# Layer 2's features in two groups, tile 0's attention core and half the shared expert before the expert loop, and other loads of the score stacks

**Trace summary.** How to read it: one execution, slowest core, us unless ns; L and a number is a source line. 1 busy time by engine, 2 the same in 40 slices (tenths; PEclk the granted TensorE clock), 3 DMA queues, 4 the chain that set the end, 5 groups by cost and what they waited for, 6 DMA issues and landing times.

```text
span 508.4 us, 8188 instructions
## 1 busy us (share of the span) xinstructions
PE 408.6 (80%) x2664; PEld 265.5 (52%) x2664; DVE 304.9 (60%) x747; ACT 186.3 (37%) x449; POOL 182.8 (36%) x241
## 2 busy tenths in 40 slices
PE   2894789869999999938998977786548079999993
PEld 2752347646666775525665744543324056666752
DVE  4649655913334663535896845527643649999834
ACT  1142330013333323615644665622112356656310
POOL 1317400100000000425645465500074059898474
PEclk9997987969999999869999999999577669999998
DMA  8982767503543221771912042000022015555464
GB/s 293 422 367 102 173 143 153 126 18 113 152 133 94 84 84 62 133 143 50 355 37 79 22 139 69 7 0 2 0 103 104 10 34 142 146 147 138 95 193 134
DMA packets 53697, 61.02 MB, mean 120 GB/s; under 512 B 21504, under 2 KB 49409, under 8 KB 52897
## 3 DMA queue, kind: packets, MB, share of 16 engines
q1 hardware_dynamic: 49577, 51.26, 34.6%
q0 software_dynamic: 3072, 8.39, 5.0%
q10 hardware_dynamic: 1008, 0.85, 0.6%
HBM read 39.45 MB, written 20.84 MB: 119 GB/s over the span
## 4 chain that ended last, share of the span: by engine, by line
PE 56%; DVE 17%; DMA 8%; ACT 6%; issue 4%; SPq 4%; POOL 3%; ACTq 1%; POOLq 0%; DVEq 0%
PE ps L1486 14%; PE ps L1412 5%; PE ps L1501 5%; PE ps L1585 4%; PE ps L1493 4%; DMA keys<-k_parts 4%; PE ps L1568 3%; POOL stack L588 3%; PE ps L1435 3%; PE ps L1448 3%; PE ps L1535 3%; PE ps L1537 2%; SPq L437 2%; PE ps L1479 2%; DVE sil L1066 2%
## 5 line engine op out<-in xcount | busy, mean ns | idle before, releaser
L1486 PE MATMUL ps<-wreg,xgT 128*128 x256 | 82.0, 445 | 16.8 <-ACT xgT L794 16.8
L607 POOL TENSOR_SCALAR_AFFINE_SELECT big<-big 128x512 f32<-128x512 f32 x32 | 20.6, 643 | 118.6 <-ACT big L777 114.4
L1486 PEld LDWEIGHTS ps<-wreg,xgT 128*128 128x128 f32 x256 | 45.9, 200 | 26.9 <-issue 18.4
L1501 PE MATMUL ps<-wreg,hT 88*128 (+1 forms) x192 | 54.6, 394 | 2.5 <-issue 1.0
L581 POOL DMA_INDIRECT xg_scratch<-xnb,slot x32 | 32.8, 1025 | 44.8 <-DVE slot L1022 35.6
L649 POOL TENSOR_TENSOR big<-stack 128x384 f32<-128x384 f32 x32 | 31.8, 996 | 30.7 <-DVE stack L1315 20.0
L1435 PE MATMUL ps<-xnb,front 128*128 128x512 f32 (+1 forms) x80 | 41.1, 668 | 0.7 <-DVE stack L1193 0.7
L1125 DVE TENSOR_REDUCE nm<-ps 128x4 f32<-128x1024 f32 x32 | 39.1, 1223 | 1.7 <-PE ps L1542 1.7
L1501 PEld LDWEIGHTS ps<-wreg,hT 88*128 88x128 f32 (+1 forms) x192 | 32.3, 194 | 7.2 <-issue 5.0
L1066 DVE SCALAR_TENSOR_TENSOR sil<-sil,ps 128x176 f32<-128x176 f32 x32 | 10.8, 337 | 38.5 <-ACT sil L709 38.5
L719 ACT ACTIVATE yb<-ps 128x256 f32<-128x256 f32 x64 | 24.6, 384 | 24.8 <-PE ps L1501 23.4
(11 more groups left out here) (201 smaller groups left out, 836.6 us busy)
## 6 DMA issues: line engine op xcount, KB each, us to landing
xg<-xg_scratch SPq DMA_DIRECT2D x64, 128.0 KB, 2.2
yg_scratch<-yb SPq DMA_DIRECT2D x64, 128.0 KB, 1.7
wreg<-in_w_in SPq DMA_DIRECT2D x1, 5632.0 KB
xg_scratch<-yb SPq DMA_DIRECT2D x1, 4096.0 KB, 18.4
wreg<-in_w_in SPq DMA_DIRECT2D x1, 4096.0 KB, 17.2
wreg<-in_w_out SPq DMA_DIRECT2D x1, 2816.0 KB
wreg<-q_parts SPq DMA_DIRECT2D x6, 384.0 KB
wreg<-in_w_out SPq DMA_DIRECT2D x1, 2048.0 KB, 8.8
```

Of the source, the lines that this page charges most:

```text
L607: nc.gpsimd.affine_select(out=w, in_=w, pattern=[[0, R0], [1, P]], compare_op=ALU.is_ge, fill=0.0, base=0, channel_multiplier=-1).then_inc ...
L1486: last = mm(bank(1, 2 * width), xgT[:, c, :], w_in[l][:, bass.ds(e, 1), c, :].rearrange("p e n -> p (e n)"), start=c == 0, stop=c == DC - 1)
L1501: last = mm(bank(3, D), hT[0:kp, k, :], w_out[l][:, bass.ds(e, 1), k, :].rearrange("p e n -> p (e n)"), start=k == 0, stop=k == kc - 1)
```

**Starting point.**

| what | value |
|---|---|
| time, median of 3 runs (lowest to highest) | 511.29 us (509.53 to 511.99) |
| the profiled execution: time, span | 510.08 us, 508.4 us |
| mean granted TensorE clock, share of full | 0.912 |
| busy: TensorE, VectorE, ScalarE, GpSimd | 408.6, 304.9, 186.3, 182.8 us |
| the chain that ended last: TensorE, VectorE, DMA, ScalarE | 56%, 17%, 8%, 6% |
| 203.4 to 228.8 us (start of the attention steps): TensorE busy, clock | 15.98 us, 0.78 |
| 308 to 333 us (last eight attention steps): VectorE busy | 13.57 us |
| 333 to 367 us (to the slots of layer 2): TensorE busy, clock | 23.55 us, 0.81 |
| 367 to 409 us (slots to the expert loop): TensorE, VectorE busy, clock | 18.38, 21.80 us, 0.70 |
| 409 to 477.5 us (layer 2's expert loop): TensorE, VectorE busy, clock | 64.84, 60.31 us, 0.95 |

**Task.**

```python
x = L0_attn_x
xn = _layernorm(x)
x = x + _L0_attn_ref(xn, ...) + _L0_ffn_ref(xn, ...)   # causal softmax attention, 32 heads; 16 experts top-2, shared expert
xn = _layernorm(x)
x = x + _L1_attn_ref(xn, ...) + _L1_ffn_ref(xn, ...)

def _softmax_kernel(x, R):                 # layer 2 ("L1"), attention features
    n = jnp.sqrt(jnp.sum(x * x, axis=-1, keepdims=True))
    x = x / jnp.maximum(n, 1e-06)
    p = jnp.einsum('...d,ed->...e', x, R)
    return jnp.concatenate([jnp.sin(p), jnp.cos(p)], axis=-1) / math.sqrt(F)
# in _L1_attn_ref, after rope on q and k (16 heads of 16, 8 key heads repeated to 16):
    kv = jnp.einsum('bhsf,bhsd->bsfd', kp, v)      # a sum over heads, token by token
    out = jnp.einsum('bhsf,bsfd->bhsd', qp, kv)    # "the core" below
    return out.reshape(b, s, hid) @ Wo.T + bo
# _L1_ffn_ref: 16 experts of width 128, top-2 of logits + bias, and one shared expert of width 256
```

**Modification.**

- Layer 2's features are computed in two groups of four tiles. Group 0's norms and arguments are spread over the last eight attention steps; its sines and cosines come just after the steps. Group 1's come after routing.
- After the last attention step, TensorE's order puts the last attention output ahead of the first shared unit, `combine` of the last two tiles goes ahead of adding the attention, and the second shared unit goes behind the logits.
- Routing's slot arithmetic has fewer instructions: two instructions give the padded counts, and one product and one reduction serve both choices.
- Tile 0's core (four quarters) is computed by VectorE alone ahead of the loop; the loop's blocks 0 to 27 do quarters 4 to 31. GpSimd has no part in tile 0.
- The shared expert's down products of tiles 0 to 3 are computed and added to x ahead of the loop, not after it. The copies of keys and values to PSUM (`keep`) go ahead of the loop too.
- Stack 2's keys are loaded in blocks 13 to 15 of layer 1's expert loop, not after it, and the weights `wqkv1` behind stack 3's queries, with waits between.
- PSUM banks and buffers change to suit; the extra semaphore waits belong to them.

Left out of the diff: `core_parts` and the products of VectorE and GpSimd, whose index becomes the quarter `c`; the same merging of two products in `weights`; the bank of `ranks`; two waits of `qkv` and `angles`; the start flag of `project`.

```diff
--- before.py
+++ after.py
@@ -41,6 +41,8 @@
 RING = (4, 4)
 LEAD = 4
+GROUPS = ((0, 4), (4, 8))
+EARLY_CORE = 4
 TURNS = NBLK // RING[0]
 assert RING[0] == RING[1] and NBLK % RING[0] == 0
...
@@ -268,7 +270,15 @@
         qkv1 = stack0[:, :].rearrange("p (i n) -> p i n", i=NT)
         feat = qkv1[:, :, 0:NQK].rearrange("p i (h f) -> p i h f", h=QKH1)
-        turns, reduced = (big[:, k * NA:(k + 1) * NA] for k in range(2))
+        NGROUP = NA // 2
+        turns = (keys[:, 2 * G0 * S // 2:2 * G0 * S // 2 + NGROUP], big[:, 2 * D * TOP * 2:2 * D * TOP * 2 + NGROUP])
+
+        def angles_of(n):
+            return angle[:, n * NGROUP:(n + 1) * NGROUP]
+
+        def by_feature(t):
+            return t.rearrange("p (i h f) -> p i h f", h=QKH1, f=FE1)
+
         rsq = rotary[:, npr:npr + NS].rearrange("p (i h) -> p i h", i=NT)
         npk = HPS * G1 * HD1
...
@@ -314,14 +328,17 @@
             return (xg, yb)[i // TPB % 2][:, i % TPB * TOP + k, :]
         def qkv_bank(l, i):
-            return 3 + i % 2 if l == 0 else {4: 0, 5: 1}.get(i, 3)
+            return 3 + i % 2 if l == 0 else {4: 0, 5: 1, 7: 2}.get(i, 3)
+
+        def rank_bank(l):
+            return 2 if l else 5
         def turn_bank(i):
-            return (3, 3) if i < NT // 2 else (2, 7)
+            return (3, 3) if i < NT // 2 else (2, 2)
         def shared_banks(l, u):
-            return (2 * (u % 2), 2 * (u % 2) + 1) if l == 0 else ((0, 1), (4, 6))[u % 2]
+            return (2 * (u % 2), 2 * (u % 2) + 1) if l == 0 else (0, 1)
         def parts_bank(i):
             return ps[:, 6 + i % 2, :].bitcast(BF16).rearrange("p (k t) -> p k t", t=P)
...
@@ -500,15 +517,19 @@
                     sp.wait_ge(ones_ready, 3)
                 if j in (4, 7, 10):
                     stack_part(1, (j - 4) // 3)
+                if j in (13, 14, 15):
+                    stack_part(2, j - 13, keys_only=True)
                 store(0, j, j % RING[0])
             sp.wait_ge(blk_Y[0], NBLK)
             for pk in range(PARTS):
-                stack_part(2, pk)
-            sp.dma_start(wqkv1, a["wqkv1"]).then_inc(wqkv1_in, 16)
+                stack_part(2, pk, queries_only=True)
+            sp.wait_ge(stack_in[2], 32 * PARTS)
             for pk in range(PARTS):
                 stack_part(3, pk, queries_only=True)
+            sp.wait_ge(stack_in[3], 16 * PARTS)
+            sp.dma_start(wqkv1, a["wqkv1"]).then_inc(wqkv1_in, 16)
             sp.wait_ge(main_done, 2 * G0)
             for pk in range(PARTS):
...
@@ -871,39 +895,49 @@
                 if s:
                     drawn(s - 1)
                 ahead(b, g, 1)
+            def sines(n):
+
+                t0, t1 = GROUPS[n]
+                act.wait_ge(args_ready, n + 1)
+                activate(feat[:, t0:t1, :, 0:FE1], by_feature(angles_of(n)), ACT.Sin).then_inc(sine_ready, 1)
+                activate(turns[n], angles_of(n), ACT.Sin, scale=0.5).then_inc(sine_ready, 1)
+                act.wait_ge(sine_ready, 3 * n + 2)
+                activate(turns[n], turns[n], ACT.Square).then_inc(sine_ready, 1)
+
+            def keep(pair):
+
+                tiles = ps[:, 4 + pair, :].rearrange("p (i n) -> p i n", i=2)
+                act.wait_ge(feat_ready, 1 if 2 * pair < GROUPS[0][1] else 2)
+                activate(tiles[:, :, 0:NK1], qkv1[:, 2 * pair:2 * pair + 2, NQ1:NQ1 + NK1], ACT.Copy)
+                activate(tiles[:, :, NK1:2 * NK1], qkv1[:, 2 * pair:2 * pair + 2, NQ1 + NK1:], ACT.Copy).then_inc(kv_kept, 1)
+
             i = NT - TPB
             drawn(NBLK - 1)
-            shared(1, SCH1, [0])
             squared(i - 2)
             attn_out(B - 1)
             turned_out(i - 2)
+            sines(0)
             squared(i - 1)
             angles_out(i - 2)
+            shared(1, SCH1, [0])
             turned_out(i - 1)
             angles_out(i - 1)
+            xT_pair(B - 1)
             shared(1, SCH1, [1])
-            xT_pair(B - 1)
+            keep(0)
+            keep(1)
+            squared(i)
+            squared(i + 1)
+            turned_out(i)
+            shared(1, SCH1, [2])
+            angles_out(i)
+            turned_out(i + 1)
+            angles_out(i + 1)
+            shared(1, SCH1, [3])
+            sines(1)
             router_exp(1)
-            for i in (NT - 2, NT - 1):
-                squared(i)
-                turned_out(i)
-                angles_out(i)
-            shared(1, SCH1, [2, 3])
-
-            act.wait_ge(args_ready, 1)
-            activate(feat[:, :, :, 0:FE1], reduced.rearrange("p (i h f) -> p i h f", i=NT, f=FE1), ACT.Sin).then_inc(feat_ready, 1)
-            activate(turns, reduced, ACT.Sin, scale=0.5).then_inc(sine_ready, 1)
-            act.wait_ge(sine_ready, 1)
-            activate(turns, turns, ACT.Square).then_inc(sine_ready, 1)
-
-            def keep(pair):
-
-                tiles = ps[:, 4 + pair, :].rearrange("p (i n) -> p i n", i=2)
-                act.wait_ge(feat_ready, 2)
-                activate(tiles[:, :, 0:NK1], qkv1[:, 2 * pair:2 * pair + 2, NQ1:NQ1 + NK1], ACT.Copy)
-                activate(tiles[:, :, NK1:2 * NK1], qkv1[:, 2 * pair:2 * pair + 2, NQ1 + NK1:], ACT.Copy).then_inc(kv_kept, 1)
-
-            keep(0)
+            keep(2)
+            keep(3)
             def hidden(j):
                 act.wait_ge(blk_HT[1], j + 1)
...
@@ -921,8 +955,6 @@
             ring = RING[1]
             for j in range(ring + 1):
                 step1(j, j % ring, j // ring)
-                if 0 < j < ring:
-                    keep(j)
             steps(act, step1, ring + 1, NBLK - 1)
             step1(NBLK - 1, ring - 1, NT - 1)
             result(1, NBLK - 1, RING[1] - 1, NBLK // RING[1] - 1)
...
@@ -998,28 +1030,25 @@
                 V.tensor_tensor(lg[:], lg[:], over_experts(lmax[:]), ALU.subtract).then_inc(lg_ready[l], 1)
                 dve.wait_ge(rank_done[l], 1)
-                done.add(V.tensor_copy(cnt[:], bank(5)[:, NT * E:NT * E + E]))
-                done.settle()
-
-                done.add(V.tensor_scalar(padm[:], cnt[:], 1.0 / P, (P - 1) / (2.0 * P), ALU.mult, ALU.add))
-                done.settle()
-                done.add(V.tensor_scalar(padm[:], padm[:], ROUND, None, ALU.add))
-                done.settle()
-                done.add(V.tensor_scalar(pad[:], padm[:], ROUND, float(P), ALU.subtract, ALU.mult))
+
+                done.add(V.tensor_scalar(padm[:], bank(rank_bank(l))[:, NT * E:NT * E + E], (P - 1) / 2.0, P * ROUND, ALU.add, ALU.add))
+                done.settle()
+                done.add(V.tensor_scalar(pad[:], padm[:], P * ROUND, None, ALU.subtract))
                 done.settle()
                 done.add(V.tensor_tensor_scan(pend[:], one16[:], pad[:], 0.0, ALU.mult, ALU.add))
                 done.settle()
                 done.add(V.tensor_tensor(base[:], pend[:], pad[:], ALU.subtract))
                 done.settle()
-                done.add(V.tensor_tensor(rank[:], bank(5, NT * E).rearrange("p (i e) -> p i e", i=NT), over_tiles(base[:]), ALU.add))
-                for k in range(TOP):
-                    done.settle()
-                    done.add(V.tensor_tensor(rtmp[:], rank[:], hot[:, k, :, :], ALU.mult))
-                    done.settle()
-                    done.add(V.tensor_reduce(slotf[:, k, :], rtmp[:], AX.X, ALU.add))
+                done.add(V.tensor_tensor(rank[:], bank(rank_bank(l), NT * E).rearrange("p (i e) -> p i e", i=NT), over_tiles(base[:]), ALU.add))
+                done.settle()
+                done.add(V.tensor_tensor(rtmp[:], hot[:], rank[:].unsqueeze(1).broadcast_to([P, TOP, NT, E]), ALU.mult))
+                done.settle()
+                done.add(V.tensor_reduce(slotf[:], rtmp[:], AX.X, ALU.add))
                 done.settle()
                 V.tensor_copy(slot[l][:].rearrange("p (k i) -> p k i", k=TOP), slotf[:]).then_inc(slots_ready[l], 1)
+                if l:
+                    shared(1, SCH1, [1])
                 done.add(V.tensor_tensor(bcmp[:], const[0:1, C_BLK:C_BLK + NBLK].unsqueeze(2).broadcast_to([1, NBLK, E]),
                                          pend[0:1, :].unsqueeze(1).broadcast_to([1, NBLK, E]), ALU.is_ge))
...
@@ -1179,6 +1207,8 @@
             def add_pair(b):
+                if b == B - 1:
+                    dve.wait_ge(combined[0], NT)
                 dve.wait_ge(wo_done[0], b + 1)
                 pair = x[:, b * TPB:(b + 1) * TPB, :].rearrange("p i d -> p (i d)")
                 V.tensor_tensor(pair, pair, bank(3), ALU.add).then_inc(x_added[0], 1)
...
@@ -1212,7 +1242,7 @@
                 V.tensor_tensor(high_out, ropes[:, 1, :, 0, :], ropes[:, 0, :, 1, :], ALU.add).then_inc(rot_ready, 1)
             def measured(b):
-                dve.wait_ge(combined[0], (b + 1) * TPB)
+                dve.wait_ge(x_added[0] if b == B - 1 else combined[0], b + 1 if b == B - 1 else (b + 1) * TPB)
                 moments(1, [b * TPB, b * TPB + 1])
             def logits_out(b):
...
@@ -1220,9 +1250,62 @@
```

(242 more changed lines are left out.)

72 lines of the change are left out of this document (37 added, 35 removed).

**Forecast.** VectorE was taken to set the stretch from slots to expert loop, with the loop keeping its pace. Gains of 8 (stack 2 wait), 6 (slots) and 11 us (slots to loop), less 2, make 23 us: 488 us, range 480 to 499.

**Effect.** The edit saved 5.1% of the run time.

The changed kernel took 489.81 us (median of 4 runs, 484.75 to 496.06) against 511.21 us (median of 4, 509.53 to 511.99). The ratio of the two times is 0.9485, 95% interval [0.9453, 0.9517], so about 484.9 us; it leaves out the two of the four runs whose mean granted clock was 0.892 and 0.904 instead of 0.93, and that is why the median of all lies 5 us higher. The run of 0.892 was traced: its clock was 0.58 over the last 37.7 us.

A forecast was written before the change was run, and what follows sets the result against it.

The forecast's parts named there:

- The wait for stack 2: Start of the attention steps: TensorE's 8.3 us wait nearly all goes through earlier key loads, 8 us gained.
- The fear that the early loads hold up layer 1's loop: Layer 1's expert loop: stack 2's early loads delay it, one part of the way to 515 us.
- The charge of 2 us for VectorE's work inside the last eight steps: Last eight attention steps: 6 us of added VectorE work, some in gaps, charged as 2 us lost.
- The slots 6 us earlier: Last attention step to the slots: shared unit, combines and slot arithmetic gain, group 0's sines cost part; 6 us earlier.
- the first shared unit leaving the path to the last attention output: Ahead of the slots: the first shared unit, 3.69 us, no longer stands before the last output.
- The combines ahead of the output: Ahead of the slots: two combines, about 2 us, move into time in which VectorE waited.
- The merged arithmetic: Ahead of the slots: merged slot arithmetic saves some 0.5 us.
- Slots to loop 11 us shorter: Slots to the first expert block: 41.5 us before, VectorE's 30 us now sets it, 11 us less.
- the 30 us of VectorE work: Slots to loop: core of 11 us, rotations, half the arguments, norms, three shared units and two adds sum to 30 us.
- The scattered rows: Slots to loop: scatter, 16 times 1.26 us, over by 21 us and its loads by 25, so hidden.
- Loop and tail unchanged: Expert loop and after: pace kept, only the last four blocks lose core work; gathers unchanged; no gain counted.
- The strongest way to slower: Half-clock TensorE, new waits in series before the loop, early loads and stretched attention steps give 515 us; slower: chance 0.02.

**Why the prediction was right, and where its steps were off.**

The prediction was 488 us with a range of 480 to 499, and the kernel took 489.81 us; the ratio 0.9485 makes 484.9 us. The two were traced on one chip, the kernel before with a span of 506.8 us and the changed kernel with 479.0 us, in an execution of 480.79 us where three others took 489.25 us or more. The span fell by 27.8 us: 12.4 us were gained at the attention steps, 5.8 us between the last step and layer 2's slots, 10.4 us between the slots and the expert loop and 1.3 us behind it, and 2.2 us were lost ahead of the steps.

Two causes carry most of it. Half of the features left the serial stretch between the slots and the loop: with that half put back the stretch took 42.4 us instead of 30.9 to 32.4 us. And TensorE's wait for stack 2, 8.3 and 10.5 us in two traces of the kernel before, went with the new order of the loads: with that order alone the eight steps around it took 32.5 instead of 40.4 us. Both are shown by traces. Timed, the new loads alone gave some 5 us, while the kernel with that half put back, which had a higher granted clock, was no slower than the changed one. The rest is in good part clock: most of the gain ahead of the slots, and some in the steps. What the prediction had wrong is its account of the stretch ahead of the slots.

- **The wait for stack 2 (forecast 8 us, nearly all of it to go).** Right. TensorE stood 8.3 us in the first trace of the kernel before and 10.5 us in the second, and the step concerned took 13.0 and 15.2 us. With the new loads it took 3.1 us. The eight steps around it fell from 40.4 us at a clock of 0.87 to 29.9 us at 1.00; with the new loads alone they took 32.5 us at 0.89, so 7.9 us of it came at a like clock and 2.6 us with the higher one. The 16 steps in the middle took 61.8 us in both kernels, and the last 1.9 us of the 12.4 us lie in the last eight steps, at 0.84 instead of 0.75. The fear that the early loads hold up layer 1's loop did not come true: its blocks kept their 2.8 us. With the new loads alone the kernel before ran at 0.9905 [0.9855, 0.9954] of its time. Which part of the new load order removes the wait (keys early, the others held back) was not tested apart.
- **The charge of 2 us for VectorE's work inside the last eight steps.** Too high, although the work was 8.6 us and not the 6 us forecast. The steps took 34.9 us at a clock of 0.76 with 22 us of VectorE work, and 34.8 us at 0.75 with 13.8 us in the kernel before; an estimate by the traces without it (28.1 us at 1.00, 33.4 at 0.80, 34.8 at 0.75) puts the cost at 1 us or less.
- **The slots 6 us earlier.** The total was met (5.8 us), in part by luck, and its parts were wrong. The prediction credited 3.69 us to the first shared unit leaving the path to the last attention output, and gave the second unit nothing. That output was added to x 13.3 us after the last values product, against 12.5 us before: a turn of rotated rows now stands ahead of the output product, and waits for VectorE, which does the combines first; and the product itself took 3.2 us instead of 2.0 us, at half clock. The rows of the changed kernel, in the trace of 479.0 us:

```profile
332.33 0.90 PE L1787 MATMUL ps<-const,wreg 128*128 128x128 f32 x3 [3.23 <-DVE wreg L1242]
333.02 3.18 PE L1744 MATMUL ps<-wo,aT 128*128 128x256 f32 x8
...
336.31 0.69 DVE L1214 TENSOR_TENSOR x<-x,ps 128x512 f32<-128x512 f32 x1 [4.04 <-PE ps L1744]
...
344.83 0.19 DVE L1251 COPY lg<-ps 128x32 f32<-128x32 f32 x1 [2.05 <-PE ps L1479]
...
351.27 0.17 DVE L1049 CAST slot<-slotf 128x16 int32<-128x16 f32 x1
```

  The same places in the first trace of the kernel before, whose last values product ended at 333.5 us (that of the changed kernel at 323.7 us):

```profile
345.33 0.69 DVE L1184 TENSOR_TENSOR x<-x,ps 128x512 f32<-128x512 f32 x1 [0.20 <-PE ps L1654]
...
359.50 0.19 DVE L1221 COPY lg<-ps 128x32 f32<-128x32 f32 x1 [3.78 <-PE ps L1395]
```

  The combines ahead of the output gave 2 us back, so the variances came 1.0 us sooner (14.8 against 15.8 us). The normalised rows came 3.6 us sooner (17.9 against 21.5 us), and that is the move of the second shared unit behind the logits: with the first unit and the combines put back in their old order, the rows started after 17.8 us. The logits came 4.8 us sooner (21.3 against 26.2 us), the rest of it because they ran at a clock of 1.00 and not 0.50. The merged arithmetic took 2.3 us where it had taken 3.1 us (forecast 0.5).

  The clock carries a good part of this term. From the rows to the slots TensorE ran at 0.50 in both traces of the kernel before and in that of it with the new loads alone, and the whole stretch took 33.4 to 33.5 us in all three. Five traces with the new order had 1.00 there and took 27.6 to 28.4 us. In a sixth, with tile 0's core put back into the loop, the clock fell there too, and the stretch took 31.9 us: the second unit, now ahead of the ranks, then took 6.3 us instead of 3.7 us. So with a low clock at that place the new order was worth 1.5 us and not 6. Why the clock stayed up in the five is open.
- **Slots to loop 11 us shorter.** Right, 10.4 us (9 us in the other two traces of the changed kernel), and VectorE is the last thing waited for, as forecast: the 30 us of VectorE work were 28.6 us, in a stretch of 30.9 us. The scattered rows had landed after 24.9 us, against 25 us forecast. What carries it is that half of the features are out of this stretch. With group 0's norms, arguments, sines and cosines put behind the routing it took 42.4 us instead of 30.9 to 32.4 us. The eighth of the core that was moved ahead of the loop works the other way: eleven microseconds of products and sums, of which taking them away again gave back only 1.3 to 2.8 us (29.6 us), since most of them lie in time in which VectorE would wait: without them it stood idle for 9.7 us of the stretch, 3.5 us of it for the last shared unit and 1.9 us for ScalarE's sines. The chain of the changed kernel just ahead of the loop, in the trace of 479.0 us:

```profile
374.89 0.61 DVE big L1359
...
379.71 0.69 DVE keys L1365
```

  The sines under them ended at 376.8 us (ScalarE's last of the three began at 375.93 and took 0.84 us), so 3.5 us of these eight operations were waited for, by the cosines and all that follows. The down products of four tiles put a wait of 0.6 us on this chain, and their adds 1.3 us of work.
- **Loop and tail unchanged.** Right within 1.3 us in these two traces: 68.4 against 69.4 us and 28.5 against 28.7 us. Four blocks without a core in them shortened the loop by 1 us at most: its pace is TensorE's 1.9 us a block. Most of the tail is sixteen gathers of GpSimd at 1.26 us each. But in the other two traces of the changed kernel the tail took 37.6 and 37.7 us at a clock of 0.58, and no trace with the tail of before did that. Whether the change makes it more frequent is open.
- **The strongest way to slower** (half-clock stretches and new waits in series) was partly there: granted clocks of 0.72 to 0.89 over the last eight steps in nearly all traces. But the kernel before, profiled a second time, had 0.75 there, so the change is not needed for it.

What stays open: the timed ratio differs by chip (0.9485, 0.955, 0.9673), and on one of them the kernel with the late features was no slower than the changed one (0.9686) although its trace has 10 us more in one stretch. Its granted clock was higher, 0.904 to 0.927 against 0.893. Whether a denser program is granted less clock there, or those few runs fell so, was not settled.

**What to carry to other kernels.**

Arithmetic that depends only on early tiles should be cut into a group and spread over steps that another engine bounds: here 8.6 us of VectorE work went into eight steps at a cost of 1 us or less, an estimate, and 10 us left a serial stretch. For each load, ask which transfer stands at the head of the queue when the loop before it ends; loads whose data and buffer are free earlier belong inside that loop. Before crediting a reordering with the duration of what it moves, follow the chain to the next operand: the unit moved away here was replaced by a wait for another engine at once. And before crediting a shorter stretch to an edit, read the clock in both traces: ahead of the slots 5.8 us were gained, and 1.5 us where the clock was low in both.

**What the runs showed of the hardware.**

TensorE's granted clock is one of two levels, 1.2 or 2.4 GHz (0.50 or 1.00 in the rows), and the same instructions get either in different executions: the last eight attention steps of the unchanged kernel took 28.1 us at 1.00 once and 34.8 us at 0.75 another time. The Trainium skill, "TensorE: Matmul & The Clock Gate", "What's actually happening", has two states and says that activity releases the throttle. The fall at 298 us of the changed kernel's trace of 479.0 us fits that: TensorE had been busy only 1.65 of 4 us. It was then busy nearly without a gap and still at half clock for some 8 us more:

```profile
294.00:298.00 4.00, 1.65 (x30) 1.28 (x31) 3.90 (x10) 1.79 (x4) 2.39 (x4) 1.00 0.11 33
298.00:302.00 4.00, 3.99 (x31) 2.87 (x34) 2.07 (x8) 2.59 (x5) 1.35 (x3) 0.51 0.02 4
302.00:306.00 4.00, 4.00 (x26) 2.87 (x18) 0.85 (x4) 1.88 (x4) 1.89 (x3) 0.50 0.13 37
```

With tile 0's core back in the loop, VectorE's two-operand arithmetic on 128x768 elements took 1.72 us beside a product of GpSimd, against 0.96 us just before it. The Trainium skill, "SBUF — State Buffer", "SBUF: two separate sides", says that a VectorE operation with two SBUF inputs and a GpSimd operation that reads SBUF lock the shared port pair for a whole instruction, and the other one blocks. The trace agrees with its 1.72 us, GpSimd having started 0.1 us earlier. In the changed kernel GpSimd's first product starts at 380.49 us, behind this arithmetic: the core done by VectorE alone ahead of the loop also keeps GpSimd out of VectorE's way.
